# Weights of chunk 0 between the two halves of x, half-tile order at the start of a macaron layer kernel

### What is the reference?

```python
# x: (16, 512, 256) f32; w_gate, w_up: (768, 256) int32; w_down: (256, 768) int32; wq, wk, wv: (256, 256) f32
def ffn(x):                      # weights times 1/127
    gate = einsum('bsd,hd->bsh', x, wg)
    up = einsum('bsd,hd->bsh', x, wu)
    return einsum('bsh,dh->bsd', silu(gate) * up, wd)

x = x + 0.5 * ffn(layernorm(x))
x = x + attention(layernorm(x))  # q, k, v with biases, rope on q and k, softmax(q k / 16) v
x = x + 0.5 * ffn(layernorm(x))
return x
```

### Which lines change?

The load of chunk 0's weights is issued between the two halves of x. VectorE normalises the first half directly after its statistics, before it takes up the second half. TensorE's list has new steps `part m half`, which do one token half of chunk 0 or 1: half 0 of both chunks, with the second half's transposes between them, then half 1 of both. ScalarE converts chunk 1's weights before it copies the second half's `xt_hi`, and chunk 2's before silu 0. There are 22 warm transposes instead of 28. The table entries made by `known` are gone, so that some waits are issued that were left out before, and three waits on weights in `down`, `project` and `values` are new.

```diff
@@ -97,7 +97,7 @@
 
 
 PLAN = steps_of("""
-    warm 28, norm 0 0, warm 4, norm 0 1, chunk 0, chunk 1, norm 1 0, chunk 2, chunk 3, chunk 4, norm 1 1, chunk 5, chunk 6, down 0 0,
+    warm 22, norm 0 0, warm 4, part 0 0, norm 0 1, part 1 0, part 0 1, part 1 1, norm 1 0, chunk 2, chunk 3, chunk 4, norm 1 1, chunk 5, chunk 6, down 0 0,
     down 0 1, down 0 2, chunk 7, down 0 3, norm 2 0, chunk 8, chunk 9, norm 2 1, chunk 10, chunk 11, project 0 0,
     project 0 1, down 1 0, down 1 1, values 0, down 1 2, down 1 3, score 0 0, norm 3 0, score 0 1, prob 0 0,
@@ -154,37 +154,37 @@
 
 STEPS = {
     "scalar": steps_of("""
-    gate_up_weight_hi 0, norm_hi 0 0, norm_hi 0 1, gate_up_weight_hi 1, silu 0, gate_up_weight_hi 2, silu 1,
+    gate_up_weight_hi 0, norm_hi 0 0, gate_up_weight_hi 1, norm_hi 0 1, gate_up_weight_hi 2, silu 0, silu 1,
     hidden_hi 0, gate_up_weight_hi 3, norm_hi 1 0, silu 2, hidden_hi 1, gate_up_weight_hi 4, silu 3, hidden_hi 2,
-    gate_up_weight_hi 5, down_weight_hi 0, silu 4, down_weight_hi 1, qkv_weight_hi 0, down_weight_hi 2,
...
     "vector": steps_of("""
-    statistics 0 0, statistics 0 1, normalise_early 0 0, normalise_early 0 1, norm_lo 0 0, norm_lo 0 1,
-    statistics 1 0, hidden 0, normalise_early 1 0, hidden 1, statistics 1 1, hidden 2, norm_lo 1 0,
-    normalise_early 1 1, hidden 3, hidden 4, norm_lo 1 1, hidden 5, hidden_lo 4, hidden_lo 5, fed 0 0, hidden 6,
...
+    statistics 0 0, normalise_early 0 0, statistics 0 1, norm_lo 0 0, normalise_early 0 1, statistics 1 0,
+    norm_lo 0 1, normalise_early 1 0, hidden 0, hidden 1, statistics 1 1, hidden 2, norm_lo 1 0, normalise_early 1 1,
+    hidden 3, hidden 4, norm_lo 1 1, hidden 5, hidden_lo 4, hidden_lo 5, fed 0 0, hidden 6, fed 0 1, statistics 2 0,
...
@@ -310,10 +310,9 @@
         def hid_tile(parts, m):
             return parts[stream_of(m) % 2][:, hidden_of(m), tokens_of(halves_of(m))]
 
-        def waits(eng, run, reached=None):
-
-
-            reached = {} if reached is None else reached
+        def waits(eng, run):
+
+            reached = {}
 
             def wait(semaphore, count, whole):
 
@@ -365,8 +364,8 @@
 
             def load_all():
                 load_x(0, 0)
+                load_gate_up(0)
                 load_x(0, 1)
-                load_gate_up(0)
                 load_gate_up(1)
                 load_x(1, 0)
                 load_gate_up(2)
@@ -761,20 +760,13 @@
                 return product
 
             def program(run):
-                reached = {}
-                wait, reuse = waits(pe, run, reached)
-
-                def known(semaphore, count, whole):
-
-                    reached[semaphore] = max(reached.get(semaphore, 0), run * whole + count)
+                wait, reuse = waits(pe, run)
                 ffn_passes = 3 if run else 2
 
                 def bank_free(step):
 
                     reuse(out_taken, earlier_in_bank(step, BANK[step], OUTS), len(OUTS))
                     reuse(turned_lo, earlier_in_bank(step, BANK[step], TURNS), len(TURNS))
-
-                    known(turned_hi, earlier_in_bank(step, BANK[step], TURNS), len(TURNS))
                     if BANK[step] in CHUNK_BANKS:
 
                         last = max(m for kind, m, *_ in PLAN[:PLAN.index(step)] if kind == "chunk" and m % 2 == CHUNK_BANKS[BANK[step]])
@@ -782,9 +774,6 @@
 
                 def norm_turn(n, half):
                     k = 2 * n + half
-                    if n in NORM_OF_ATTENTION:
-
-                        known(out_taken, earlier_in_bank(("norm", n, half), BANK["norm", n, half], OUTS), len(OUTS))
                     bank_free(("norm", n, half))
                     turned_ps = banks[BANK["norm", n, half]]
                     for u in range(HALF_TILES):
@@ -807,49 +796,39 @@
                     if halves[-1] == halves_of(m)[-1]:
                         last.then_inc(ready, 1)
 
+                SIDES = ((GATE, gate_ps, gate_ready), (UP, up_ps, up_ready))
+
+                def weights_of(m):
+
+                    if run == 0 and m < CHUNKS:
+                        wait(gate_up_ready, m + 1, CHUNKS)
+
+                def part(m, half):
+
+                    tokens = tokens_of((half,))
+                    weights_of(m)
+                    for w, ps, ready in SIDES:
+                        wait(turned_hi, TURNS["norm", 0, half] + 1, len(TURNS))
+                        products(ps[m][:, tokens], with_hi(m, w, 0, tokens), last=False)
+                    for w, ps, ready in SIDES:
+                        with_lo(m, w, ps, ready, (half,))
+
                 def chunk(m):
-                    stream, h = stream_of(m), hidden_of(m)
-                    n = NORM_OF_STREAM[stream]
-
-                    parts = [(half,) for half in (0, 1)] if m == 0 else [halves_of(m)]
-                    if run == 0 and 0 < m < CHUNKS:
-                        wait(gate_up_ready, m + 1, CHUNKS)
-
-                        if m > 1:
-                            known(*gated_done(m - 2))
-                    sides = ((GATE, gate_ps, gate_ready), (UP, up_ps, up_ready))
-                    for halves in parts:
-                        tokens = tokens_of(halves)
-                        for w, ps, ready in sides:
-                            if h == 0 and w == GATE:
-                                if m == FULL_STEPS + CHUNKS:
-
-                                    wait(*gated_done(m - 2))
-                                    known(turned_hi, TURNS["norm", n, halves[-1]] + 1, len(TURNS))
-                                wait(turned_hi, TURNS["norm", n, halves[-1]] + 1, len(TURNS))
-                                if m > 0:
-
-                                    known(*gated_done(m - 2))
-                                    reuse_known = earlier_in_bank(("chunk", m), f"gate{m % 2}", OUTS)
-                                    known(out_taken, reuse_known, len(OUTS))
-                            if m == 2 * CHUNKS + 1:
-
-                                wait(qk_taken, 4 * BATCHES, 4 * BATCHES)
-                                known(*gated_done(m - 2))
-                                known(hid_ready, m - 1, CHUNK_STEPS)
-                            if halves == parts[0]:
-
-                                if m > 1:
-                                    wait(*(gated_done(m - 2) if w == GATE else (hid_ready, m - 1, CHUNK_STEPS)))
-                                if h < 2:
-                                    reuse(out_taken, earlier_in_bank(("chunk", m), f"{('gate', 'up')[w]}{m % 2}", OUTS), len(OUTS))
-                            products(ps[m % 2][:, tokens], with_hi(h, w, n, tokens), last=False)
-                            if m > 0:
-                                with_lo(m, w, ps, ready, halves)
-                        if m == 0:
-
-                            for w, ps, ready in sides:
-                                with_lo(m, w, ps, ready, halves)
+                    stream, h, halves = stream_of(m), hidden_of(m), halves_of(m)
+                    n, tokens = NORM_OF_STREAM[stream], tokens_of(halves)
+                    weights_of(m)
+                    for w, ps, ready in SIDES:
+                        if h == 0 and w == GATE:
+                            wait(turned_hi, TURNS["norm", n, halves[-1]] + 1, len(TURNS))
+                        if m == 2 * CHUNKS + 1:
+
+                            wait(qk_taken, 4 * BATCHES, 4 * BATCHES)
+
+                        wait(*(gated_done(m - 2) if w == GATE else (hid_ready, m - 1, CHUNK_STEPS)))
+                        if h < 2:
+                            reuse(out_taken, earlier_in_bank(("chunk", m), f"{('gate', 'up')[w]}{m % 2}", OUTS), len(OUTS))
+                        products(ps[m % 2][:, tokens], with_hi(h, w, n, tokens), last=False)
+                        with_lo(m, w, ps, ready, halves)
 
                 def down_part(stream, t, h):
                     hi, lo = (part[stream % 2][:, h, t * P:(t + 1) * P] for part in (hid_hi, hid_lo))
@@ -864,9 +843,8 @@
                             down_pair(stream, t)
                         return
                     step = ("down", stream, t)
-                    if t == 0:
-
-                        known(*lo_done(chunk_step(stream, 0, t)))
+                    if run == 0 and stream == 0 and t == 0:
+                        wait(down_ready, 3, 3)
                     bank_free(step)
                     for h in range(CHUNKS):
                         last = down_part(stream, t, h)
@@ -883,6 +861,8 @@
 
                 def project(b, w):
                     n = NORM_OF_ATTENTION[b]
+                    if run == 0 and b == 0:
+                        wait(qkv_lo_ready, w + 1, 3)
                     if w == Q:
 
                         wait(turned_lo, TURNS["norm", n, 1] + 1, len(TURNS))
@@ -901,6 +881,8 @@
 
                 def values(b):
                     n = NORM_OF_ATTENTION[b]
+                    if run == 0 and b == 0:
+                        wait(qkv_lo_ready, V + 1, 3)
```

(44 more changed lines are left out.)

### Where does the old version spend its time?

How to read it: one execution, slowest core, us unless ns; L and a number is a source line. 1 busy time by engine, 2 the same in 40 slices (tenths; PEclk the granted TensorE clock), 3 DMA queues, 4 the chain that set the end, 5 groups by cost and what they waited for, 6 DMA issues and landing times.

```text
span 133.5 us, 2194 instructions; the slowest of 8 cores (132.5 to 133.5 us)
## 1 busy us (share of the span) xinstructions
PE 125.1 (94%) x794; PEld 110.7 (83%) x794; DVE 88.7 (66%) x227; ACT 72.6 (54%) x144; POOL 64.6 (48%) x75
## 2 busy tenths in 40 slices
PE   5969999999999999999997989999999899999990
PEld 5958885998888899779787778888999799999980
DVE  0388794884665867988896886867979167354321
ACT  4037999975889135055541284637376631977300
POOL 2222295329899859715326349303358002467510
PEclk9999999999999999999999999999999999999998
DMA  4899960000000000000000000000000000300022
GB/s 136 150 336 279 356 202 0 0 2 2 0 5 0 0 0 0 0 0 5 0 0 0 0 2 5 0 0 0 0 0 0 5 0 0 157 0 5 0 79 79
DMA packets 3033, 6.02 MB, mean 45 GB/s; under 512 B 592, under 2 KB 720, under 8 KB 3024
## 3 DMA queue, kind: packets, MB, share of 16 engines
q1 hardware_dynamic: 3024, 5.90, 14.5%
HBM read 4.85 MB, written 1.05 MB: 44 GB/s over the span
## 4 chain that ended last, share of the span: by engine, by line


## 5 line engine op out<-in xcount | busy, mean ns | idle before, releaser
L444 POOL TENSOR_TENSOR hid_lo<-hid,hid_hi 128x512 fp32r<-128x512 f32 (+1 forms) x28 | 29.2, 1060 | 22.7 <-ACT hid_hi L534 22.7
L667 DVE TENSOR_TENSOR hid<-gated,up_ps 128x512 f32<-128x512 f32 (+1 forms) x30 | 17.4, 580 | 11.8 <-PE up_ps L760 6.9
L432 POOL TENSOR_TENSOR rstd<-var_eps,minus_half 128x2 f32<-128x2 f32 x12 | 9.4, 785 | 30.4 <-DVE var_eps L627 30.4
L760 PE MATMUL gate_ps<-xt_hi,gate_up_hi 128*128 128x512 f32 (+1 forms) x62 | 17.0, 356 | 0.3 <-ACT xt_hi L513 0.3
L525 ACT ACTIVATE gated<-gate_ps 128x512 f32<-128x512 f32 (+1 forms) x24 | 11.7, 489 | 10.2 <-PE gate_ps L760 9.5
L760 PE MATMUL gate_ps<-xt_lo,gate_up_hi 128*128 128x512 f32 (+1 forms) x62 | 16.5, 347 | 0.0
L760 PE MATMUL up_ps<-xt_hi,gate_up_hi 128*128 128x512 f32 (+1 forms) x62 | 16.2, 342 | 0.0
L760 PE MATMUL up_ps<-xt_lo,gate_up_hi 128*128 128x512 f32 (+1 forms) x62 | 16.1, 342 | 0.0
L534 ACT ACTIVATE hid_hi<-hid 128x512 fp32r<-128x512 f32 (+1 forms) x30 | 15.8, 540 | 0.3 <-DVE hid L667 0.3
L621 DVE BATCH_NORM_STATS2 bn<-resid 128x6 f32<-128x256 f32 x24 | 9.0, 417 | 5.7 <-DMA resid<-x 5.5
L760 PEld LDWEIGHTS gate_ps<-xt_lo,gate_up_hi 128*128 128x128 f32 x62 | 10.6, 189 | 1.9 <-DVE xt_lo L650 0.4
(11 more groups left out here) (133 smaller groups left out, 337.9 us busy)
## 6 DMA issues: line engine op xcount, KB each, us to landing
gate_up_int<-gate_up SPq DMA_DIRECT2D x6, 256.0 KB, 7.0
resid<-x SPq DMA_DIRECT2D x4, 256.0 KB, 5.8
turned_qk<-down SPq DMA_DIRECT2D x1, 768.0 KB, 9.8
cross<-qkv SPq DMA_DIRECT2D x2, 256.0 KB, 10.0
rope_sb<-rope SPq DMA_DIRECT2D x1, 512.0 KB, 10.0
out<-resid SPq DMA_DIRECT2D x1, 512.0 KB, 2.6
out<-resid SPq DMA_DIRECT2D x2, 256.0 KB, 2.0
prob<-qkv SPq DMA_DIRECT2D x1, 256.0 KB, 10.4
```

The source lines that it names most:

```text
L432: nc.gpsimd.tensor_tensor(rstd[:, half], var_eps[:, half], minus_half[:], ALU.pow).then_inc(rstd_ready, 1)
L444: nc.gpsimd.tensor_tensor(hid_tile(hid_lo, m), hid[:, m % 3, tokens], hid_tile(hid_hi, m).bitcast(F32), ALU.subtract).then_inc(hid_lo_read ...
L667: nc.vector.tensor_tensor(hid[:, m % 3, tokens], gated[:, m % 2, tokens], up_ps[m % 2][:, tokens], ALU.mult).then_inc(hid_ready, 1)
L760: product = nc.tensor.matmul(out, lhs_t, rhs, start=(first and n == 0), stop=(last and n == len(terms) - 1))
```

### How fast was the old version?

| | |
|---|---|
| time, median of 3 | 134.89 us (134.81 to 135.2) |
| the profiled execution's own time | 135.39 us |
| its span, slowest core (all cores) | 133.5 us (132.5 to 133.5) |
| busy: TensorE, VectorE, ScalarE, GpSimd | 125.1, 88.7, 72.6, 64.6 us |
| bytes read, written | 4.85 MB, 1.05 MB |

### Faster or slower?

Run time went up by 1.0%.

The change made the kernel slower: 136.34 us median (135.71 to 137.27) against 134.87 us (134.81 to 135.2), a ratio of 1.0105 with a 95% interval of 1.0079 to 1.013. The four executions fall into two pairs. In 135.71 and 135.85 us every core was granted at least 0.99 of TensorE's full clock on average; in 136.84 and 137.27 us core 5 had 0.986 and 0.982 and was the slowest core by far (135.0 and 135.5 us, the median core 133.3 and 133.4). Executions of 146 us and more, in which several cores ran at 0.82 to 0.91 of the clock, occur with the kernel before as well and are left out throughout.

A forecast was written before the change was run, and what follows sets the result against it. TensorE, busy 94% of the span, was taken as the bound: chunk 2 near 13.7 instead of 14.13 us saves 0.4 us, kept whole to the end with waits at nothing, giving 134.5 us, range 133.8 to 135.1.

The forecast's parts named there:

- Arrivals read off one core: First loads: the two arrivals exchanged, weights at about 6.6 us, second half of x at about 7.4 instead of 6.62.
- The sum behind the arrival: Start of chunk 2: second half of x at 7.39 gives 10.4 us; three parts (2.8 to 3.0) and transposes (0.4) give 13.7.
- The order on VectorE: VectorE at the start: first half normalised at about 5.4 us, no longer behind the second half's statistics.
- ScalarE at 22 us: ScalarE, full from 18 to 22 us: one weight copy fewer before silu 2, so it moves forward about 0.4 us.
- the first products start earlier: TensorE at the start: weight conversion and transposed copy end near 7.9 us, first products some 1.8 us earlier.
- this does not reach the end: Start of TensorE: second half of x becomes the new gate, so only 0.4 us is saved at chunk 2.
- the added waits cost nothing: TensorE's program: added waits are for semaphores long reached, counted as nothing.
- a shift at chunk 2 is carried to the end nearly whole: After chunk 2 and silu 2: no load gates anything, so the shift of about 0.4 us stays whole to the end.
- The counter-case: Load queue: second half of x lands nearer 8.3 us than 7.4, giving about 135.4 us; chance of slower 0.17.

### Why was the prediction wrong?

I predicted 134.5 us, 0.4 us faster, with a range to 135.1; measured were 136.34 us, 1.05% slower. The steps in turn:

**The cause.** The change moved the start of the second half's normalisation from 6.68 to 9.33 us on the median core, and from then on the start of the kernel hung on it: chunk 2 began 4.53 to 4.55 us later on seven of eight cores, at 13.86 instead of 13.33 us on the median. Chunks 0 and 1 are done in four parts ahead of it, one for each chunk and half of the tokens; two of them need that half, and a third stands behind its transposes. Two ties hold it back, each of them enough alone. One is the load: in third place of the queue the second half of x is taken up at 7.2 to 8.0 us on the six cores that wait for it, in second place it was at 4.45 to 6.62. The other is VectorE's list, in which the low part of the first half, which needs the converted weights, stands ahead of the second half's normalisation. With the old load order put back in the changed kernel only the second tie is left: the normalisation started at 9.15 us on the median core, chunk 2 at 13.77, and the times were 135.72 to 135.80 us, 0.7 us above the kernel before beside them, against 0.8 with the whole change (all without a core of low clock). With both ties undone such executions took 135.02 to 135.39 us, on the mean 0.3 us above the kernel before (134.65 to 135.14 beside them). What is left there is that VectorE still takes up the second half only after it has normalised the first, so that its normalisation starts at 8.13 instead of 6.68 us and chunk 2 at 13.50 instead of 13.33, and a longer wait for ScalarE of 0.11 us (below). The exchange of the loads in the old lists, the first tie alone, made the kernel 2.0% slower with a core of low clock in every execution; with ten more warm transposes and no such core it was still 1.6 us slower.

**Arrivals read off one core: the step that failed first.** The forecast took the landing times from the slowest core, core 2, where the second half of x was used at 6.62 us, and let it fall back by 0.8 us to 7.4. It landed at 7.2 to 8.0 us, up to 0.6 us later than reckoned on the core that now sets the time. The starting point was wrong as well: on five of the eight cores that half had landed by 4.45 to 4.71 us, before VectorE got to it, and did not gate anything. There the change turns a load with slack into the last one. That execution of the kernel before was also a late one: it took 135.39 us, and the forecast took the 0.4 us that it saw on core 2 off the median of 134.89. This accounts for the distance to 135.78 us, the mean of the two executions without a core of low clock: 0.8 us of the 1.3 because chunk 2 starts at 14.46 on the slowest core and not at 13.7, 0.5 because of the execution that the rows came from. Core 2 itself did gain (chunk 2 at 14.13 before and 13.18 after), and the slowest core became another one, at 14.46. The Trainium skill, page "DMA: Bandwidth & Descriptors", section "Queues, rings and completion order", says that on each of the DMA engines descriptors are consumed in ring order. The traces of before and after agree: whichever load is second is used from 4.2 to 6.8 us, whichever is third from 6.7 to 8.3.

**The sum behind the arrival.** The forecast had chunk 2 at 13.7 with a load at 7.39, 6.3 us later. It is 6.50 us on the slowest core (7.96 to 14.46). This step held within 0.2 us; what it left out is that the same lists lose when the load is early, since they no longer use the time before the weights to finish both norms. One reading in it was a little off: from the second half's normalisation to chunk 0 it is 0.99 us before (8.69 to 9.68), not 0.96.

**The order on VectorE.** The forecast treated the new lists as a pure gain of the first half. With the loads put back they cost 0.65% (1.0036 to 1.0094) by themselves, 0.5% without the one execution of four that had a core of low clock, through the tie above and because the second half's transposes now stand on TensorE between the first products (10.02 to 10.37 us on core 0 of that run) instead of ahead of the weights' arrival.

**ScalarE at 22 us.** The forecast let the copy that TensorE waits for at 22 us move forward by the same 0.4 us. It did not: TensorE waits 0.39 to 0.41 us there instead of 0.28 to 0.30, on all eight cores, and that is nearly all of the 0.12 us behind chunk 2. The same wait of 0.39 to 0.41 us stands in the three other kernels that keep the new lists, and 0.28 to 0.31 in the three that keep the old ones. With the new lists the first silu starts only 1.34 to 1.36 us ahead of chunk 2, on every core, instead of 2.23 to 2.26. Two short pauses that ScalarE had before (0.20 and 0.19 us on core 2, at 15.35 and 17.17) are gone, and it still reaches that copy late. That the half-tile order of the products is what holds the first silu back was not tried by itself.

**The clock.** The forecast had no term for it, and it is the second part of the loss. Two of the four executions of the changed kernel had core 5 at 0.982 and 0.986 of full clock and took 136.84 and 137.27 us, 1.3 us more than the other two. In the 17 executions of the kernel before whose clocks are known no core had less than 0.99. I have no trace of the changed kernel with such a core. The trace of the kernel with only the loads exchanged has one: after a wait of 1.77 us TensorE ran at 1.2 GHz from about 9.6 to 13 us, and its chunk 2 started 8.68 us after the statistics instead of 7.51. With ten more warm transposes in that kernel a core of low clock stood in one of four executions instead of in three of three. That idling at the start brings the fall is therefore likely, and not shown: a core of that kernel waited 2.05 us, one with 28 warm transposes 2.83 us, and both kept the full clock. In the changed kernel TensorE is busy 0.94 us of the two between 8 and 10 us on core 5, against 2.00 before, and its means of 0.986 and 0.982 are of the size that one such stretch gives (3.4 us at half clock in 135 make 0.987); where they arose no trace shows. Six warm transposes more at the very start did not prevent it (137.25 us with core 5 at 0.984). By the Trainium skill, page "TensorE: Matmul & The Clock Gate", section "Part 1: The HAM clock gate", the gate has two states, 1.2 and 2.4 GHz; the trace agrees, with 0.50 for three full microseconds and 1.00 before and after.

**Split of the loss.** Between executions without a core of low clock: 135.78 against 134.87 us, the median of the kernel before, 0.9 us (0.8 against its mean, 134.94). Two of four with 1.3 us more make 0.6 to 0.7 on the mean. Of the 0.7 us of the median core's span 0.53 arise before chunk 2 and 0.12 behind it. The last is not the waits: with the waits alone that stretch took 119.38 us, like before, and the ratio was 1.0013 (0.9987 to 1.004). It is there in the kernels that keep the new lists (119.46 to 119.55), and nearly all of it lies in the wait for ScalarE at 22 us.

**What held.** That the first products start earlier (7.35 to 8.22 us instead of 8.65 to 9.68), that this does not reach the end, that the added waits cost nothing, and that a shift at chunk 2 is carried to the end nearly whole. The counter-case that the prediction named, the second half landing too late, with 135.4 us, was the right kind of case and too small, for it was reckoned from a core that had been late already, in an execution that was late itself.

### What carries over to other kernels?

Read the arrivals of loads on all cores before moving one: the slowest core of one execution may be one of the few where the load you push back was already the gate (here three of eight), and on the others you spend slack that does not show there. When a list of steps is put in a new order, ask for each step what it waits for and what stands behind it; here one short subtraction that needs the weights held up a normalisation that did not. And look at a pause of TensorE at the start twice, once for the wait and once for the clock: in the one trace that has the fall, TensorE ran at half clock for 3.4 us afterwards on one core of eight, and the slowest core sets the time.

### What did the runs show of the hardware?

The same load is used at very different times on the cores of one execution, all of which run the same program: before, the second half of x was used without a wait at 4.45 us on core 1 and came at 6.62 on core 2. With the change the second load, the weights, came at 4.24 us on core 0 and 6.79 on core 4; with the loads alone exchanged and 38 warm transposes the third load came at 5.74 us on core 7 and 8.29 on core 4.

A pause of TensorE does not by itself decide whether the clock falls: with the loads alone exchanged core 3 fell to 0.50 after a wait of 1.77 us, and in the same execution core 5 kept 1.00 through one of 2.83 us.

A recorded clock of 1.00 is no proof of the pace in the first microseconds. On that core 5 the record says 1.00 throughout, but TensorE worked on 7 and 6 warm transposes in the third and fourth microsecond (from 2 to 4 us) and on 12 in the sixth (5 to 6 us).
